# The fusion stage in another order: masks before the second normalisation, states after the scores, newest rows turned last, unread products gone

**Trace summary.** The page is one execution under the profiler, slowest core; times in us unless marked ns, Lnnn a source line. Parts: engine busy times, 40 slices in busy tenths (PEclk is TensorE's granted clock), DMA queues, the critical chain, the costliest instruction groups (busy, mean ns, idle before and its releaser), DMA issues. The chain is left out here.

```text
span 3137.9 us, 85515 instructions
## 1 busy us (share of the span) xinstructions
PE 2831.0 (90%) x31402; PEld 2378.4 (76%) x31403; DVE 1838.9 (59%) x5024; ACT 962.9 (31%) x2567; POOL 1412.2 (45%) x1950
## 2 busy tenths in 40 slices
PE   8998887888769999999999999999964999999998
PEld 8997774777437777777777777777754998899888
DVE  2107886788636777777777777777753332232222
ACT  0125553555323333333333333333310111111111
POOL 4403331344113556555565565555552444444443
PEclk9999998999859999999999999999977999999999
DMA  7860000000010111111111111111116555655553
GB/s 226 260 194 1 0 0 1 1 0 0 1 32 17 40 42 32 42 41 32 42 37 37 41 32 41 42 32 42 40 33 231 193 187 172 190 183 187 177 175 111
DMA packets 148146, 249.88 MB, mean 80 GB/s; under 512 B 47151, under 2 KB 111662, under 8 KB 147624
## 3 DMA queue, kind: packets, MB, share of 16 engines
q1 hardware_dynamic: 86168, 101.61, 11.1%
q10 hardware_dynamic: 35360, 99.89, 10.0%
q0 software_dynamic: 26352, 44.60, 4.1%
HBM read 185.05 MB, written 65.69 MB: 80 GB/s over the span
## 5 line engine op out<-in xcount | busy, mean ns | idle before, releaser
L1442 PE MATMUL m_y<-m_wo,m_hidT 128*128 x1836 | 331.8, 332 | 0.7 <-DVE m_ob L1519 0.7
L1343 POOL DMA_INDIRECT out<-m_ob,m_ids x153 | 158.9, 1038 | 377.6 <-DVE m_ob L1519 370.4
L1442 PEld LDWEIGHTS m_y<-m_wo,m_hidT 128*128 128x128 f32 x1836 | 302.6, 194 | 1.3 <-issue 1.0
L1507 DVE TENSOR_SCALAR m_hidT<-m_u 128x384 f32<-128x384 f32 x153 | 85.4, 558 | 304.3 <-PE m_u L1431 302.5
L828 POOL TENSOR_SCALAR f_ob<-f_rt 99x192 f32<-99x192 f32 x192 | 180.8, 951 | 164.6 <-DVE f_rt L1233 164.5
L962 PE MATMUL f_quad<-f_wv,f_xT 128*99 128x256 f32 (+1 forms) x768 | 196.7, 391 | 64.0 <-DVE f_at L1109 64.0
L1425 PE MATMUL m_u<-m_xa,m_wi 128*128 128x128 f32 x1836 | 233.0, 276 | 23.0 <-issue 21.5
L819 POOL DMA_INDIRECT expert_table<-f_tid_i,f_slot x192 | 193.4, 1007 | 111.8 <-DVE f_slot L1193 64.8
L1425 PEld LDWEIGHTS m_u<-m_xa,m_wi 128*128 128x128 f32 x1836 | 226.2, 193 | 17.0 <-issue 17.0
L1377 ACT ACTIVATE m_hidT<-m_u 128x384 f32<-128x384 f32 x153 | 75.2, 491 | 509.3 <-PE m_u L1431 506.1
L962 PEld LDWEIGHTS f_quad<-f_wv,f_xT 128*99 128x99 f32 (+1 forms) x768 | 115.9, 164 | 120.8 <-DVE f_at L1109 88.9
(11 more groups left out here) (244 smaller groups left out, 7125.5 us busy)
## 6 DMA issues: line engine op xcount, KB each, us to landing
m_wi<-in_wi ACTq DMA_DIRECT2D x153, 576.0 KB
t_patches<-in_patches SPq DMA_DIRECT2D x49, 768.0 KB, 5.3
token_rows<-f_rt SPq DMA_DIRECT2D x64, 150.0 KB
token_rows<-f_rt SPq DMA_DIRECT2D x64, 148.5 KB
image_rows<-t_image ACTq DMA_DIRECT2D x49, 192.0 KB, 5.2
f_image<-image_rows SPq DMA_DIRECT2D x128, 73.5 KB
m_wo<-in_wo SPq DMA_DIRECT2D x1, 9216.0 KB, 25.4
token_rows<-f_rt SPq DMA_DIRECT2D x64, 116.7 KB
```

Source lines behind the costliest of these rows:

```text
L1343: pool.indirect_dma_start(out=out.rearrange("b t n -> (b t) n"), out_offset=bass.IndirectOffsetOnAxis(ap=idt[:, p:p + 1], axis=0), in_=ob[ ...
L1442: mm = pe.matmul(ps_y[:, 0:D], hidT[:, par, f, :], wo[:, ds(e, 1), f, :].rearrange("p e n -> p (e n)"), start=(f == 0), stop=(f == FC - 1))
```

**Old kernel.**

| what | value |
|---|---|
| time, median of 3 | 3136.95 us |
| the profiled execution: its time, its span | 3139.69 us, 3137.9 us |
| busy in the span | PE 90%, VectorE (DVE) 59%, GpSimd (POOL) 45%, ScalarE (ACT) 31% |
| fusion stage | from about 950 to about 2350 us |
| one turn, from the first transpose of the rows to route (L895) to that of the next turn, 1500.35 and 1521.92 us | 21.57 us |
| TensorE's unread products (L1020) from 1000 to 2280 us | 354 matmul instructions, 120.1 us busy |
| conversion of the token numbers on VectorE (L1192), same stretch | x60, mean 1307 ns |
| normalisation of the newest rows on VectorE (L1199), same stretch | x177, mean 368 ns |

**Task.**

```python
h = jnp.concatenate([tok(x), txt(x_txt)], axis=1)        # 1 + 196 + 77 = 274 rows of 192
h = h + attn(_layernorm(h))
h = h + ffn(_layernorm(h))

def _layernorm(x, eps=1e-05):
    return (x - mean(x)) / sqrt(var(x) + eps)

# attn: 4 heads of 64, causal linear attention, gated
q, k, v = elu(x @ Wq) + 1, elu(x @ Wk) + 1, x @ Wv
S_t = S_(t-1) + k_t v_t ;  z_t = z_(t-1) + k_t ;  out_t = (q_t S_t) / max(q_t . z_t, 1e-6)
result = (out @ Wo) * sigmoid(x @ Wg)
# ffn: rows by rms, argmax router over 16 experts, 64 rows at most per element and expert,
# relu(x @ wi[e]) @ wo[e]; rows of no expert pass through; x + router_prob * that
```

**Patch.** The order of work in a turn is changed, and some work goes to another engine:

- VectorE: the first two feature maps and the masks come ahead of the second normalisation (`ln2`). The first normalisation (`ln`) is taken off VectorE; ScalarE does it as scale times h plus bias, GpSimd works out the bias `nb1` (minus mean times 1/std) with two more small operations. The two additions of epsilon and the conversion of the token numbers become tensor_tensor operations with constant tiles `eps` and `none`. `xT` is copied after `oT`.
- TensorE: `states` of element i-2 comes behind its scores in turn i; it was behind the newest rows' transposes of the turn before. It writes bank 0 and not bank 5. The newest rows are turned after the attention's output, into banks 5 and 6 and not 1 and 2. `keep_busy` and its three calls go.
- ScalarE: the copy of the states comes behind the reads of the projections; the copies of the newest rows come behind that of the attention's output.

```diff
@@ -660,8 +660,10 @@
         mv1, mv2 = S.sb("mv1", [CH, NC_, 2]), S.sb("mv2", [CH, NC_, 2])
         ve1, ve2 = S.sb("ve1", [CH, NC_]), S.sb("ve2", [CH, NC_])
         rs1, rs2, rms = S.sb("rs1", [CH, NC_]), S.sb("rs2", [CH, NC_]), S.sb("rms", [CH, NC_])
-        ms1, ms2, ms3 = (S.sb(n, [CH, NC_]) for n in ("ms1", "ms2", "ms3"))
+        ms0, ms1, ms2, ms3 = (S.sb(n, [CH, NC_]) for n in ("ms0", "ms1", "ms2", "ms3"))
         ln = S.sb("ln", [CH, NC_, D])
+        nb1 = S.sb("nb1", [CH, NC_])
+        eps, none = S.sb("eps", [CH, NC_]), S.sb("none", [CH, NC_])
 
         xT = S.sb("xT", [128, 2, 2, PADT])
         e_sb = S.sb("e", [128, 4, SEQ])
@@ -711,7 +713,7 @@
              "nT_ready", "lg_done", "ex_in", "ex_ready", "rp_ready", "hot_ready", "cum_done", "slots_ready", "ob_ready",
              "pool_chain", "chain", "passed_dve", "passed_pool"))
         LOADS = 11
-        MADE = 16
+        MADE = 18
 
         def turns(engine, turn):
 
@@ -782,6 +784,8 @@
             pool.memset(va[:], 1.0).then_inc(made, 1)
             pool.memset(minus_half[:], -0.5).then_inc(made, 1)
             pool.memset(ones[:], 1.0).then_inc(made, 1)
+            pool.memset(eps[:], LN_EPS).then_inc(made, 1)
+            pool.memset(none[:], 0.0).then_inc(made, 1)
             pool.iota(tid[:], [[CH, NC_]], base=0, channel_multiplier=1, allow_small_or_imprecise_dtypes=True).then_inc(made, 1)
             pool.wait_ge(made, MADE)
             pool.wait_ge(loaded, 16 * LOADS)
@@ -806,7 +810,13 @@
                     pool.tensor_tensor(rms[:], ms3[:], minus_half[:], ALU.pow).then_inc(rms_ready, 1)
                 if a:
                     pool.wait_ge(var1, i + 1)
-                    pool.tensor_tensor(rs1[:], ve1[:], minus_half[:], ALU.pow).then_inc(rstd1, 1)
+                    if i >= 1:
+                        pool.wait_ge(ln1, i)
+                    ch.step(pool.tensor_tensor(rs1[:], ve1[:], minus_half[:], ALU.pow))
+                    ch.settle()
+                    ch.step(pool.tensor_tensor(ms0[:], mv1[:, :, 0], rs1[:], ALU.mult))
+                    ch.settle()
+                    pool.tensor_tensor(nb1[:], none[:], ms0[:], ALU.subtract).then_inc(rstd1, 1)
                 if c:
                     q = 1 - p2
                     pool.wait_ge(normed, i - 2)
@@ -852,6 +862,9 @@
                         act.wait_ge(fm, 4 * (i - 1) + n + 1)
                         act.activation(e_sb[:, n, :], B[3 + n][:, 0:SEQ], ACT.Exp)
                         act.activation(r_sb[:, n, :], B[3 + n][:, 0:SEQ], ACT.Relu).then_inc(qk_read, 1)
+                if b2:
+                    act.wait_ge(st_done, i - 1)
+                    act.activation(st[:], B[0][:, 0:4 * (AD + 1)].rearrange("p (g n e) -> p g n e", g=2, n=2), ACT.Copy).then_inc(st_ready, 1)
                 if b1:
                     act.wait_ge(vg_done, 4 * (i - 1) + 1)
                     act.activation(va[0:CH, q, 0:2, :, 0:AD], B[3][0:CH, :].rearrange("p (c h e) -> p c h e", c=2, h=AH), ACT.Copy).then_inc(vg_ready, 1)
@@ -869,15 +882,19 @@
                     act.wait_ge(kt_turned, i)
                     act.activation(kt[:], B[0][0:CH, :].rearrange("p (c n) -> p c n", c=2), ACT.Copy).then_inc(kt_ready, 1)
                 if a:
-                    act.wait_ge(xT_turned, i + 1)
-                    act.activation(xT[0:D1, p2, 1, 0:SEQ], B[2][0:D1, 0:SEQ], ACT.Copy)
-                    act.activation(xT[D1:128, p2, 1, 0:SEQ], B[2][0:D1, 0:SEQ], ACT.Copy).then_inc(xT_hi, 1)
-                if b1:
-                    act.wait_ge(st_done, i)
-                    act.activation(st[:], B[5][:, 0:4 * (AD + 1)].rearrange("p (g n e) -> p g n e", g=2, n=2), ACT.Copy).then_inc(st_ready, 1)
+                    act.wait_ge(rstd1, i + 1)
+                    if i >= 1:
+                        act.wait_ge(xT_turned, i)
+                    for n in range(NC_):
+                        mm = act.activation(ln[:, n, :], h[:, p4, n, :], ACT.Identity, scale=rs1[:, n:n + 1], bias=nb1[:, n:n + 1])
+                    mm.then_inc(ln1, 1)
                 if b2:
                     act.wait_ge(oT_turned, i - 1)
                     act.activation(oT[:, 0, 0:SEQ], B[1][:, 0:SEQ], ACT.Copy).then_inc(oT_ready, 1)
+                if a:
+                    act.wait_ge(xT_turned, i + 1)
+                    act.activation(xT[0:D1, p2, 1, 0:SEQ], B[6][0:D1, 0:SEQ], ACT.Copy)
+                    act.activation(xT[D1:128, p2, 1, 0:SEQ], B[6][0:D1, 0:SEQ], ACT.Copy).then_inc(xT_hi, 1)
                 if c:
                     act.wait_ge(ex_in, i - 2)
                     act.activation(ex[:], less[:], ACT.Exp).then_inc(ex_ready, 1)
@@ -888,12 +905,12 @@
             pe.wait_ge(loaded, 16 * LOADS)
             pe.wait_ge(made, MADE)
 
-            def turned(source):
+            def turned(source, low, high):
 
                 for n in range(NC_):
                     rows, to = slice(0, C_LEN[n]), slice(C_OFF[n], C_OFF[n] + C_LEN[n])
-                    pe.transpose(B[1][:, to], source[rows, n, 0:D0], ident[rows, rows])
-                    mm = pe.transpose(B[2][0:D1, to], source[rows, n, D0:D], ident[rows, rows])
+                    pe.transpose(low[:, to], source[rows, n, 0:D0], ident[rows, rows])
+                    mm = pe.transpose(high[0:D1, to], source[rows, n, D0:D], ident[rows, rows])
                 return mm
 
             def attend(m, p2, projected):
@@ -905,8 +922,6 @@
                             if n == 0:
                                 if projected:
                                     pe.wait_ge(qk_read, 4 * (m + 1) + 2 * g + r + 1)
-                                elif g == 1:
-                                    pe.wait_ge(st_ready, m + 1)
                             rows, to = slice(AD * r, AD * r + AD), slice(C_OFF[n], C_OFF[n] + C_LEN[n])
                             mm = pe.matmul(B[3 + 2 * g + r][0:CH, to], qk[rows, p2, 2 + g, C_OFF[n]:C_OFF[n] + CH], qk[rows, p2, g, to],
                                            start=True, stop=True)
@@ -916,6 +931,7 @@
             def keys_turned(m, p2):
 
                 pe.wait_ge(fm, 4 * m + 8)
+                pe.wait_ge(st_ready, m)
                 for j in range(2):
                     for g in range(2):
                         to = slice((2 * j + g) * 128, (2 * j + g + 1) * 128)
@@ -925,14 +941,14 @@
             def states(m, p2):
 
                 pe.wait_ge(kt_ready, m + 1)
-                pe.wait_ge(vg_ready, 4 * m + 3)
+                pe.wait_ge(vg_ready, 4 * m + 1)
                 for g in range(2):
                     for upto in range(2):
                         for j in range(upto + 1):
                             for r in range(2):
                                 head, rows = 2 * g + r, slice(0, C_LEN[j])
                                 col = (2 * g + upto) * (AD + 1)
-                                mm = pe.matmul(B[5][AD * r:AD * r + AD, col:col + AD + 1], kt[rows, j, head * AD:head * AD + AD],
+                                mm = pe.matmul(B[0][AD * r:AD * r + AD, col:col + AD + 1], kt[rows, j, head * AD:head * AD + AD],
                                                va[rows, p2, j, head, :], start=(g == 0 and upto == 0), stop=(j == upto), skip_group_check=True)
                 mm.then_inc(st_done, 1)
 
@@ -941,7 +957,6 @@
                 pe.wait_ge(xT_hi, m + 1)
                 if attended:
                     pe.wait_ge(vg_ready, 4 * m)
-                    pe.wait_ge(st_ready, m)
                 for w, first in ((wq, 0), (wk, 2)):
                     for c in range(2):
                         if first + c == 3 and finished:
@@ -1014,11 +1029,6 @@
                                    start=(jj == 0), stop=(jj == NC_ - 1))
                 mm.then_inc(cum_done, 1)
 
-            def keep_busy(n):
-
-                for _ in range(n):
-                    pe.matmul(B[0][:, 0:DIM], wq[:, 0, 0:128], wv[:, 0, :], start=True, stop=True)
-
             def turn(i, p4, a, b1, b2, c, d):
                 p2 = p4 % 2
                 q2 = 1 - p2
@@ -1030,13 +1040,12 @@
                     if c and not b1:
                         pe.wait_ge(h2_ready, i - 2)
                     attend(i - 2, p2, projected=b1)
-                    if b1 and c:
-                        keep_busy(1)
+                    states(i - 2, p2)
                 if b1:
                     values_gate(i - 1, q2, attended=b2)
                 if c:
                     pe.wait_ge(normed, i - 2)
-                    turned(rt[:, q2, :, :]).then_inc(nT_turned, 1)
+                    turned(rt[:, q2, :, :], B[1], B[2]).then_inc(nT_turned, 1)
                 if b1:
                     keys_turned(i - 1, q2)
                 if b2:
@@ -1049,30 +1058,28 @@
                             mm = pe.matmul(B[7][0:CH, n * RW:(n + 1) * RW], nT[:, k, C_OFF[n]:C_OFF[n] + CH], wr[:, k, :],
                                            start=(k == 0), stop=(k == 1))
                     mm.then_inc(lg_done, 1)
```

(51 more changed lines are left out.)

**After the run.** New time over old: 0.9619, so faster.

The changed kernel takes 3016.31 us (median of four runs, 3015.01 to 3020.24), the kernel before 3136.22 us in the runs beside it: a ratio of 0.9619, 95% interval 0.9603 to 0.9636.

The account below looks back on a forecast made before the run. The fusion stage was taken as bound by TensorE: about 0.8 plus 1.25 us, 2.05 us a turn, make 125 us in some 61 turns, 3012 us. A little added for GpSimd's chain gives 3014 us, range 2992 to 3052.

Parts of the forecast that it names:

- The two places of the loss, and their sizes: On TensorE's path: about 0.8 us gained ahead of the values, about 1.25 us in the tail, about 2.05 us a turn.
- 61 turns of it, and nothing elsewhere: Fusion stage: about 2.05 us less in each of some 61 full turns, 125 us in all, giving 3012 us.
- The states fill that time.: TensorE, between scores and values: masks done as the scores end or shortly after, the states' 0.92 us filling that time.
- The newest rows' transposes cover the copies.: TensorE's tail: these transposes, estimated at 0.6 us, cover the copies of the attention's output; tail 3.35 to 3.45 us, from 4.66.
- The work taken off VectorE only gives slack.: VectorE: the work moved off it gives only slack, with no gain of its own counted.
- The clock.: TensorE without unread products: half clock one turn in eight, 156 us more, 3170 us; held unlikely, slower given 0.04.
- GpSimd's chain eats a part.: Routed rows' output to second normalisation's factors: starts later, some 0.8 us to spare; may eat part, little added, 3014 us.

**Why the prediction came out as it did, and which of its steps did not hold.**

The forecast was 3014 us, the measurement 3016.31 us, 120 us less than before. The main cause is VectorE's order: with the masks ahead of the second normalisation TensorE no longer waits for them. That edit alone took the kernel before from 3137.71 to 3062.25 us, 75 of the 120 us. Before, TensorE's values waited for the masks for 62.5 us in 60 turns, and the masks stood on VectorE behind a normalisation that itself waited 1.0 us a turn for a factor from GpSimd.

- **The two places of the loss, and their sizes.** The forecast counted a gain of 0.8 us between the scores and the values, and of 1.25 us between the attention's quotient and the next turn. Measured were 0.89 and 1.32 us, so 2.21 us and not 2.05 us a turn. Both sizes held; two of the reasons given for them, below, did not.
- **61 turns of it, and nothing elsewhere.** So the forecast counted. 2.21 us in 61 turns would be 135 us, and the turns did give that (135.5 us from the first to the last transposes of the rows to route). But the pipeline's start took 4.0 us longer (the first of these transposes starts at 986.4 and not 982.4 us) and its end 0.9 us, so that the fusion stage gave 130.6 us; and the expert stage, not touched by the change, took 5.8 us more. Some 10 us gained more than forecast in the turns and some 11 us lost around them cancelled; that the total is within 3 us is partly luck.
- **"The states fill that time."** The forecast put the states' products (0.92 us) behind the scores, into the time in which TensorE had waited for the masks. This step failed. The sum was right, but there was no time left to fill: with the masks first and nothing put behind the scores, the values start 1.67 us after the scores do, which is the scores' own 1.65 us. The states there cost about what they take. With them moved back behind the router's product, into the wait for the quotient, the changed kernel went from 3016.31 to 2985.74 us, 0.43 us in each turn.
- **"The newest rows' transposes cover the copies."** The forecast put them into TensorE's wait for the copies of the attention's output. They do cover it, but that earned nothing as things stood. In the changed kernel TensorE waits 0.47 us for the quotient just ahead; turned before it, the same transposes fill that wait and leave the copies' 0.58 us open. The kernel so changed took 3015.53 us. The tail's 1.32 us came from what left it, the states (0.85 us from start to start) and one unread product (0.53 us). The rows' place counts only when that other wait is filled by something else.
- **The work taken off VectorE only gives slack.** This held for the changed kernel: with the normalisation on VectorE again and the old conversions it took 3017.00 us.
- **The clock.** The forecast took the unread products for cost alone and held a fall of the clock unlikely, since TensorE's gaps would be no longer than before. For the whole change that is right: the longest wait that comes back each turn was 1.04 us and is 0.47 us, and the granted clock is 1.00 in both. The products were not idle weight before, though: taken out alone, they made the kernel slower, 3165.55 against 3131.82 us. Without them the wait for the masks was 1.65 us a turn (85.8 us in 52 turns), the clock fell to near 1.2 GHz behind it in about half of the turns, and such a turn took 22.92 us instead of 21.03. That is 19.7 us up to the expert stage in the profiled executions; another 8.8 us came in the expert stage, for a reason that was not tested. The forecast had this mechanism as its strongest way to a slower kernel, and it is real; what shuts it out is the masks' new place: with that added, the kernel without unread products is at 1.00 and takes 3043.36 us.
- **GpSimd's chain eats a part.** The forecast feared that the routed rows would come later, as they hang on factors that GpSimd works out for the second normalisation. They did not: TensorE has no wait for the routed rows but at the start of the stage, and VectorE waited for GpSimd's factors for 0.3 us in 1180 us.

So the 120 us are, in this order: masks first, 75 us; unread products off once the wait is gone, 12 to 19 us more; states, newest rows and ScalarE's work together, the 27 us from 3043.36 to 3016.31 us (31 us by the ratios to the kernel before), in which the states' place is a loss of about 30 us. The other two had to bring it back and more: with the states in the tail, they made 0.93 us in each turn, of which, by the traces, some 0.6 us come from the newest rows' transposes, which stand where TensorE had waited for the copies; these two were not run apart.

**What to carry to other kernels.**

Before taking filler work off TensorE, look whether a wait stands beside it: remove the wait first, then the filler; in the other order the same edit lost 34 us here. Look also at what the late operation is queued behind: here it was another engine's result that it did not need. Work moved into a wait is only worth its place while the wait is there; after each edit read again which wait is left, since the states were best where the quotient was waited for and not where the masks had been. And an edit that measures nothing in one order (here the newest rows' place or VectorE's relief, one of them at least) can be worth its time once another stands right, so undoing parts one by one from the end does not add up to the whole.

**What the runs showed of the hardware that was not expected.**

- The expert stage's code is the same in all eight kernels, yet from its first to its last transpose of rows it takes 724.7 and 720.9 us in the two that keep the unread products, and 730.5 to 733.5 us in the six without. TensorE's idle time put down to nothing in the profile ("issue") ahead of its up products is 21.5 and 20.6 us against 29.8 to 32.0 us, in 12 pieces of at most 2.5 us against 6 pieces of at most 5.7 us. The programs differ there only in how much stands ahead. That is one trace each, and the cause was not tested.
- A tiny VectorE operation can take the time of its neighbour on GpSimd. The conversion of 3 numbers per partition takes 1.30 us when it starts under GpSimd's addition of 1.40 us, and 0.17 us at the least, both in the trace of the kernel before. The Trainium skill, "SBUF — State Buffer", section "SBUF: two separate sides", says that a port pair shared by the two engines is an exclusive lock, which whichever starts first holds for its whole instruction, and that an operation of VectorE with two inputs in SBUF takes part in it against a GpSimd operation that reads SBUF. The trace agrees: the addition of epsilon ahead of the second normalisation, made a tensor_tensor by the change, took 0.73 us at 1502.30 us and so ended at 1503.03 us, as GpSimd's addition from 1501.60 us did at 1503.00 us (it was 0.66 us before, as tensor_scalar); the same operation ahead of the first normalisation took 0.16 us at 1510.24 us, where GpSimd was idle. The conversion did fall to 0.19 us, but it also ran ahead of GpSimd's addition (1511.44 against 1511.85 us), so whether its new form or its new moment helped is open; in its old form, in the changed kernel with VectorE's work put back, it again ran under GpSimd's addition and took 1.30 us.
- The values' matmuls at 2.84 us behind one wait and 1.54 us behind another of the same 1.65 us, in one trace: a granted clock read over a long stretch (0.97) hides stretches at half.
